# Cross-attention and quantised FFN: last gated tile and last down tile in halves, maxima tile by tile, first rounded batch in single tiles

**Trace summary.** One profiled execution on the slowest core, in us unless ns is written; L12 is line 12 of the kernel. 1 busy time (PEld: TensorE's weight loads), 2 busy tenths in 40 slices (PEclk: granted clock), 3 DMA queues, 4 the chain that ended last, 5 costly groups with the idle time before them and its releaser, 6 DMA issues. The chain is left out here.

```text
span 541.4 us, 7345 instructions
## 1 busy us (share of the span) xinstructions
PE 526.0 (97%) x2450; PEld 344.7 (64%) x2450; DVE 438.0 (81%) x808; ACT 300.2 (55%) x449; POOL 149.7 (28%) x101
## 2 busy tenths in 40 slices
PE   7889999999999999999999999999999999999996
PEld 6767788888888888888888444444444444344442
DVE  5687998979889799797678687778878777699984
ACT  4675674756557566575423645554554543976610
POOL 3369256745466455564231000000000000000000
PEclk9999999999999999999999999999999999999999
DMA  8925559695685966952467529578301102779774
GB/s 269 267 88 136 153 180 173 180 240 175 176 147 176 234 170 173 166 175 78 99 89 179 217 62 329 215 179 268 107 10 39 39 0 71 298 290 401 258 254 157
DMA packets 77600, 93.61 MB, mean 173 GB/s; under 512 B 36096, under 2 KB 54528, under 8 KB 75008
## 3 DMA queue, kind: packets, MB, share of 16 engines
q1 hardware_dynamic: 77568, 93.21, 62.4%
HBM read 59.77 MB, written 25.43 MB: 157 GB/s over the span
## 5 line engine op out<-in xcount | busy, mean ns | idle before, releaser
L1302 PE MATMUL gu<-hid,gu_T 128*128 128x512 f16 x504 | 112.9, 379 | 0.0
L1302 PEld LDWEIGHTS gu<-hid,gu_T 128*128 128x128 f16 x504 | 49.3, 98 | 59.5
L1119 ACT ACTIVATE hid<-gu,gu_mul 128x512 f32<-128x512 f32 x64 | 43.9, 686 | 56.1 <-PE gu L1302 48.1
L1211 DVE SCALAR_TENSOR_TENSOR hid<-gu,gu_mul,hid 128x512 f32 (+1 forms) x64 | 47.8, 748 | 30.0 <-PE gu L1302 18.2
L858 PE MATMUL mm<-wm_hi,p_hi 128*128 128x512 f32 x128 | 52.7, 412 | 1.8 <-DVE wm_lo L566 1.8
L1219 DVE TENSOR_REDUCE hmax<-hid 128x1 f32 (+2 forms) x48 | 53.2, 1120 | 0.7 <-DVE hid L1211 0.7
L858 PE MATMUL mm<-g_hi,c_hi 128*128 128x512 f32 x128 | 49.9, 390 | 1.7 <-issue 1.7
L858 PE MATMUL mm<-cT_hi,qT_hi 128*128 128x512 f32 x128 | 50.6, 395 | 0.7 <-DVE cT_lo L560 0.7
L1149 ACT ACTIVATE h<-hid,inv 128x1024 int8<-128x1024 f32 (+3 forms) x31 | 43.5, 1480 | 13.4 <-DVE gu_T L1248 13.4
L448 ACT ACTIVATE probs<-probs,nmax 128x512 f32<-128x512 f32 x32 | 23.1, 721 | 49.8 <-DVE nmax L617 49.7
L860 PE MATMUL mm<-wm_hi,p_lo 128*128 128x512 f32 x128 | 50.2, 393 | 0.0
(11 more groups left out here) (151 smaller groups left out, 1021.9 us busy)
## 6 DMA issues: line engine op xcount, KB each, us to landing
h_dram<-hid SPq DMA_DIRECT2D x3, 2816.0 KB, 9.3
hid<-h_dram SPq DMA_DIRECT2D x3, 2816.0 KB, 12.4
cb<-in_ctx_dram SPq DMA_DIRECT2D x28, 256.0 KB, 7.9
cx<-in_ctx_dram SPq DMA_DIRECT2D x7, 1024.0 KB, 10.4
x<-in_x_dram SPq DMA_DIRECT2D x5, 1024.0 KB, 6.2
x_dram<-x SPq DMA_DIRECT2D x20, 256.0 KB, 2.5
xq<-x_dram SPq DMA_DIRECT2D x5, 1024.0 KB, 10.5
x<-x_dram SPq DMA_DIRECT2D x5, 1024.0 KB, 4.9
```

What stands on the lines that cost most here:

```text
L1119: nc.scalar.activation(silu[SILU_AT[i]], gu[2 * (i % 3)][:], ACT.Silu, scale=gu_mul[:, 0, i:i + 1]).then_inc(silu_done, 1)
L1211: nc.vector.scalar_tensor_tensor(hid[:, b % SLOTS, i * L:(i + 1) * L], gu[2 * (i % 3) + 1][:], gu_mul[:, 1, i:i + 1], silu[SILU_AT[i]], AL ...
L1302: last = nc.tensor.matmul(gu[2 * (i % 3) + g][:], gu_T[:, g, h, i * P:(i + 1) * P], xT[p][:, h, :], start=h == 0, stop=h == T - 1)
```

**Old kernel.**

| | us |
|---|---|
| Time, median of 3 runs (540.52 to 540.85) | 540.55 |
| Profiled execution, its own time | 543.3 |
| Span of the profiled execution | 541.4 |
| TensorE matmul (PE) busy | 526.0 (97%) |
| VectorE (DVE) busy | 438.0 (81%) |
| ScalarE (ACT) busy | 300.2 (55%) |

**Reference program.**

```python
def _act_fake_quant(x, clip_factor):
    scale = jax.nn.sigmoid(clip_factor) * jnp.max(jnp.abs(x)) / QMAX   # one maximum over the whole tensor
    return jnp.clip(_ste_round(x / scale), -QMAX - 1.0, QMAX) * scale
...
xq = _act_fake_quant(x, clip_x[0])
gate = jnp.einsum('bsh,ih->bsi', xq, _weight_fake_quant(w_gate))
up = jnp.einsum('bsh,ih->bsi', xq, _weight_fake_quant(w_up))
h = _act_fake_quant(jax.nn.silu(gate) * up, clip_down[0])
return jnp.einsum('bsi,hi->bsh', h, _weight_fake_quant(w_down))
...
x = x + _L0_ffn_ref(_layernorm(x, axis=-1), ...)
```

**Patch.** The last gated tile of the last batch is computed in two halves of 256 columns, each half of gate and up in banks of its own, and SiLU, product and maximum follow by halves; in the last batch tiles 8 and 9 are reduced singly, and the others in pairs directly behind their second tile. The first rounded batch goes in pieces of one tile (tile 0 by halves, as before) and then of two. The last output tile is computed, scaled, added and stored in two halves of 256 columns, in two banks.

```diff
+            LAST_MAXED = ((0, 2, 1), (2, 4, 3), (4, 6, 5), (6, 8, 7), (8, 9, 8), (9, 10, 9))
+            HALVES = (slice(0, L // 2), slice(L // 2, L))
             PIECES = ((0, 1), (1, 3), (3, 6), (6, NI))
+            FIRST_PIECES = ((1, 2), (2, 3), (3, 4), (4, 5), (5, 7), (7, 9), (9, NI))
...
@@ block.sync
-                            for t in range(T):
+                            for t in range(T - 1):
                                 sp.wait_ge(y_added, T * s + t + 1)
                                 sp.dma_start(out_t[batch2[s]][:, t, :], ring[s % 4][:, t, :]).then_inc(stored[s % 4], 16)
+                            for h in range(2):
+                                sp.wait_ge(y_added, T * B + h)
+                                sp.dma_start(out_t[batch2[s]][:, T - 1, HALVES[h]],
+                                             ring[s % 4][:, T - 1, HALVES[h]]).then_inc(stored[s % 4], 16)
...
@@ block.scalar
+                            if last and i == NI - 1:
+                                act.wait_ge(hidden, NI * b + i - 1)
+                                for h in range(2):
+                                    act.wait_ge(gate_done, NI * B + h)
+                                    nc.scalar.activation(silu[SILU_AT[i]][:, HALVES[h]],
+                                                         gu[2 * ((i - 2 * h) % 3)][:, 0:L // 2], ACT.Silu,
+                                                         scale=gu_mul[:, 0, i:i + 1]).then_inc(silu_done, 1)
+                                continue
...
+                        if s == 0:
+                            for half in HALVES:
+                                nc.scalar.activation(h8[:, 0, half], hid[:, slot2(0), half], ACT.Copy,
+                                                     scale=inv[:, 1:2]).then_inc(h_rounded, 1)
-                        for k, (a, b) in enumerate(PIECES):
+                        for k, (a, b) in enumerate(PIECES if s else FIRST_PIECES):
                             if s:
-                                act.wait_ge(h_int, pieces(s - 1, k))
+                                act.wait_ge(h_int, pieces(s - 1, k) if s > 1 else first_tiles(b))
...
@@ block.vector
+                    def last_hidden(h):
+                        i, bank = NI - 1, gu[2 * ((NI - 1 - 2 * h) % 3) + 1]
+                        dve.wait_ge(silu_done, NI * B + h)
+                        dve.wait_ge(up_done, NI * B + h)
+                        nc.vector.scalar_tensor_tensor(hid[:, (B - 1) % SLOTS, i * L:(i + 1) * L][:, HALVES[h]],
+                                                       bank[:, 0:L // 2], gu_mul[:, 1, i:i + 1],
+                                                       silu[SILU_AT[i]][:, HALVES[h]], ALU.mult, ALU.mult).then_inc(hidden, 1)
...
+                            if last and i == NI - 1:
+                                for h in range(2):
+                                    last_hidden(h)
+                                    dve.wait_ge(hidden, NI * b + NI + h)
+                                    nc.vector.tensor_reduce(hmax[:, NM + h:NM + h + 1],
+                                                            hid[:, b % SLOTS, i * L:(i + 1) * L][:, HALVES[h]], AX_X,
+                                                            ALU.max, apply_absolute_value=True).then_inc(hmaxed, 1)
+                                continue
...
+                    def finish_last():
+
+                        s = B - 1
+                        for t in range(T - 1):
+                            scale(s, t)
+                            add(s, t)
+                        for h, bank in enumerate((yb[2 * T - 1], yb[0])):
+                            dve.wait_ge(down_done, T * B + h)
+                            dve.wait_ge(y_added, T * s + 1)
+                            part = yd[:, 0, HALVES[h]]
+                            nc.vector.tensor_tensor(part, bank[:, 0:D // 2], d_mul[:, HALVES[h]], ALU.mult).then_inc(y_scaled, 1)
+                            r = ring[s % 4][:, T - 1, HALVES[h]]
+                            dve.wait_ge(y_scaled, T * B + h)
+                            nc.vector.tensor_tensor(r, part, r, ALU.add).then_inc(y_added, 1)
...
@@ block.tensor
+                        if i == NI - 1 and static(b, B - 1):
+                            for half in range(2):
+                                if half:
+                                    pe.wait_ge(hidden, NI * b + i - 1)
+                                for g, done in enumerate((gate_done, up_done)):
+                                    for h in range(T):
+                                        last = nc.tensor.matmul(gu[2 * ((i - 2 * half) % 3) + g][:, 0:L // 2],
+                                                                gu_T[:, g, h, i * P:(i + 1) * P], xT[p][:, h, HALVES[half]],
+                                                                start=h == 0, stop=h == T - 1)
+                                    last.then_inc(done, 1)
+                            return
...
+                            if s == B - 1 and t == T - 1:
+                                break
...
+                    def last_down():
+
+                        pe.wait_ge(y_scaled, T * (B - 1))
+                        for h, bank in enumerate((yb[2 * T - 1], yb[0])):
+                            for i in range(NI):
+                                last = nc.tensor.matmul(bank[:, 0:D // 2], hq[1][:, i, (T - 1) * P:T * P],
+                                                        wd_T[:, i, HALVES[h]], start=i == 0, stop=i == NI - 1)
+                            last.then_inc(down_done, 1)
```

More of the change, by code:

```diff
@@ L940, in ffn, with first_tiles @@
             MAXED = ((0, 2, 4), (2, 4, 5), (4, 6, 7), (6, 8, 8), (8, NI - 1, NI - 1), (NI - 1, NI, NI - 1))
+            LAST_MAXED = ((0, 2, 1), (2, 4, 3), (4, 6, 5), (6, 8, 7), (8, 9, 8), (9, 10, 9))
             NM = len(MAXED)
+            HALVES = (slice(0, L // 2), slice(L // 2, L))
             PIECES = ((0, 1), (1, 3), (3, 6), (6, NI))
             NP = len(PIECES)
+            FIRST_PIECES = ((1, 2), (2, 3), (3, 4), (4, 5), (5, 7), (7, 9), (9, NI))
+            NF = len(FIRST_PIECES) + 2
+            assert len(LAST_MAXED) == NM
             def pieces(s, k):
-                return NP * s + k + 2
+                return NF + NP * (s - 1) + k + 1
+            def first_tiles(b):
+                return 2 + sum(lo < b for lo, _ in FIRST_PIECES)
             with ExitStack() as ctx:
@@ L985, in ffn @@
                 spare = sb("spare", [P, 1], F32)
-                hmax = sb("hmax", [P, NM + 1], F32)
+                hmax = sb("hmax", [P, NM + 3], F32)
                 gu = [*(pb(f"gu{i}", [P, 512], F32) for i in range(4)), zt[0], zt[1]]
@@ L1068, in load_residual @@
                         sp.dma_start(ring[s % 4][:], x1_dram[batch2[s]].rearrange("p (t d) -> p t d", t=T)).then_inc(r_in[s % 4], 16)
-                    sp.wait_ge(hidden, NI * B)
+                    sp.wait_ge(hidden, NI * B + 1)
                     load_residual(2)
@@ L1074, in _ @@
                         if s < SPILL:
-                            sp.wait_ge(h_rounded, pieces(s, NP - 1))
+                            sp.wait_ge(h_rounded, NF + NP * s)
                             sp.dma_start(hid[:, slot2(s), :], h_dram[s]).then_inc(slot_back[s], 16)
@@ L1083, in _ @@
                         else:
-                            for t in range(T):
+                            for t in range(T - 1):
                                 sp.wait_ge(y_added, T * s + t + 1)
                                 sp.dma_start(out_t[batch2[s]][:, t, :], ring[s % 4][:, t, :]).then_inc(stored[s % 4], 16)
+                            for h in range(2):
+                                sp.wait_ge(y_added, T * B + h)
+                                sp.dma_start(out_t[batch2[s]][:, T - 1, HALVES[h]],
+                                             ring[s % 4][:, T - 1, HALVES[h]]).then_inc(stored[s % 4], 16)
                     for i in range(3):
                         sp.wait_ge(stored[i], 32)
-                    sp.wait_ge(stored[3], 16 * (T + 1))
+                    sp.wait_ge(stored[3], 16 * (T + 2))
                 @block.gpsimd
@@ L1094, in _ @@
                     gp.wait_ge(hrun, B)
-                    nc.gpsimd.partition_all_reduce(top[:], hmax[:, NM:NM + 1], P, ALL_MAX).then_inc(top_all, 1)
+                    nc.gpsimd.partition_all_reduce(top[:], hmax[:, NM + 2:NM + 3], P, ALL_MAX).then_inc(top_all, 1)
                     gp.wait_ge(top_all, 1)
@@ L1140, in round_hidden @@
                             act.wait_ge(slot_back[s - SLOTS], 16)
-                        for k, (a, b) in enumerate(PIECES):
-                            if s:
-                                act.wait_ge(h_int, pieces(s - 1, k))
[L1144 to L1148, removed]
+                        if s == 0:
[3 more added lines that the diff above has]
+                        for k, (a, b) in enumerate(PIECES if s else FIRST_PIECES):
```

(37 more changed lines are left out.)

**Estimate beforehand.** The end was taken to be set by a chain of waits through VectorE, ScalarE and TensorE at the last batch's end, first down batch and last tile: -0.5 + 0.6 - 0.9 = -0.8 us, so 539.8 us, range 539.0 to 540.7.

**Outcome.** The kernel needs nearly the same time, 0.35% less.

The change makes the kernel faster: 538.64 us against 540.54 us in the same rounds (20 runs each), ratio 0.9965 with a 95% interval of 0.9955 to 0.9974, which is 1.4 to 2.4 us. The forecast was 539.8 us, range 539.0 to 540.7.

The account below looks back on a forecast made before the run.

Parts of the forecast that it names:

- The chain to the last maximum: End of the last batch's last gated tile: single maxima and half products and maxima end the chain 0.5 us earlier.
- more pauses like the 0.54 us one: Last gated tile on VectorE: further pauses like that before the old 0.69 us maximum could eat the 0.5 us gain.
- The first rounded batch: Four more ScalarE pieces: TensorE ends it about 1.1 us earlier, then waits in the second batch; net 0.6 us later.
- The last tile: Last down tile: scale and add on 256 columns, third tile's add gone from the end; gain 0.9 us.
- The condition that products of half width cost half: Last down tile: the 0.9 us gain was forecast provided half-width products cost half.
- The strongest way to slower: Half-width products at whole-width pace add up to 2.4 us at the end, about 542.0 us; slower overall: chance 0.05.

**Why the prediction came out too small.**

The main cause of the outcome is the last output tile. Put alone into the kernel before, it ends the span 1.35 us earlier, counted from the maximum over all columns of the seventh batch, the last event ahead of the changed work (102.72 to 101.37 us). The earlier last maximum adds 0.76 us, and the small first pieces take 0.57 us back. Together that is -1.54 us; the changed kernel's trace has -1.52. The median difference is 1.9 us, with an interval of 1.4 to 2.4, and the fastest runs of the two kernels differ by 1.63 us (539.78 and 538.15). What lies between 1.52 and 1.9 is not resolved by these runs.

- **The chain to the last maximum was put at -0.5 us; it is -0.76.** This term was sized too small. The single maximum ahead of the last tile lets its products start 0.57 us earlier (16.82 us before, 16.25 after), much as forecast. The other 0.19 us comes behind that start: from there to the last maximum it took 2.00 us before and 1.81 after. The prediction had the two halves total no more than the old pair of product and maximum, and feared more pauses like the 0.54 us one ahead of the old last maximum. But the halves are the shorter ones only because the old pair held that pause: with a whole last tile and no pause inside, the pair took 1.62 and 1.63 us in two runs.

  And the pause did not eat the gain, it left the changed kernel's last steps. With early single maxima but a whole last tile, a 0.43 us pause stood ahead of the last product, and the gain was 0.43 us. With eleven single maxima and no halves it fell ahead of tile 8's product, and the last maximum started at 18.02 us, level with the changed kernel's 18.06. Each time it stood ahead of the 17th product or maximum of the batch. In the changed kernel that is the first half product, ahead of which the maximum of tile 9 is still running, so VectorE does not stand idle there. That the pause runs hidden under that maximum is read from its place, not shown: the chain has 0.54 us there without a wait, but 0.36 us ahead of tile 8's product too. So the maxima and the place of the pause make this gain; half-width arithmetic isn't needed for it.

- **The first rounded batch was forecast to gain 1.1 us at TensorE and to hand it back with 0.6 us more; the cost came out as forecast, at 0.57 us.** TensorE started the second batch 1.61 us earlier, 0.76 of it from the earlier maximum, so the pieces brought 0.85 us rather than 1.1. It then stood for 1.26 us until the second batch's last piece was cast. With the old pieces put back into the changed kernel, that piece was cast 0.74 us earlier after the last maximum, the same products ran without a wait and ended at 40.47 us instead of 41.04, and the span ended 0.55 us earlier. A start that is ahead of the feeding engine is worth nothing: ScalarE spent four more fixed costs, and its last piece, not TensorE, sets the end of the second batch.

- **The last tile was put at -0.9 us; up to the last add it is -1.01.** From the last product to the last add it took 1.91 us before and 0.90 after. The order of the adds alone brought 0.47 us of that (1.44 us instead of 1.91), the half width the other 0.54. The condition that products of half width cost half held: the two halves of the tile, 22 products of 256 columns, took 2.41 us, against 11 x 0.216 = 2.37 us for the whole ones. The strongest way to slower, products of half width at whole pace, did not come about; with 2.4 us more it would have been 542.2 us rather than the 542.0 named.

- **The last store had no term in the sum; it is worth -0.35 us.** This step failed outright: the prediction stopped at the last add and counted nothing for what follows. That took 2.59 us before and 2.24 us after. With the last tile stored whole in the otherwise changed kernel it was 2.56 us, so the size of the last transfer (256 or 128 KB) makes about 0.3 us of it. The Trainium skill, "DMA: Bandwidth & Descriptors", section "Anatomy of one DMA — SWDGE (gpsimd) path", fits a DMA issued by GpSimd by about 2.0 us fixed plus bytes over 436 KB per us. Carried over to these stores, which SyncE issues, 128 KB less would be an estimated 0.30 us, and the 0.32 us measured here agrees.

The sum failed by these three sizes, 0.26 + 0.11 + 0.35 us. With them as measured it comes to -1.5 us, or 539.0 us, the lower end of the range, which reached down no further, as if all of them could not fall on one side. The median of 538.64 us lies another 0.4 us lower, and that rest stays open. A gain of over 0.2% was given a chance of 0.28; it was 0.35%.

**What to carry to other kernels.**

Follow the end through the last transfer: what waits for the last store gets shorter with that store (about 0.3 us here for 128 KB less), and an add that belongs to another tile may sit in the tail. Ahead of a faster start, ask which engine feeds the batch behind it: each piece carries ScalarE's fixed cost (0.19 us net here), and what is spent on the first batch is missing in the second; without the small first pieces the changed kernel's span ended 0.55 us earlier, so a change made of several parts is worth measuring part by part. Where the start of a kernel scatters by more than the change is worth, count positions in both traces from the last event that the change doesn't touch.

**What the runs showed of the hardware.**

A VectorE instruction on two elements took 5.01 us in the kernel before and 1.28 us after, far from the change, in the attention. The timeline around it, VectorE and GpSimd, before:

```profile
47.91 5.07 POOL L380 TENSOR_TENSOR x<-x,bias 128x512 f32<-128x512 f32 x4
...
47.99 5.01 DVE L700 TENSOR_SCALAR expc<-expc 128x2 f32<-128x2 f32 x1 [2.25 <-ACT expc L546]
```

and after:

```profile
47.21 6.04 POOL L380 TENSOR_TENSOR x<-x,bias 128x512 f32<-128x512 f32 x4
...
47.27 1.28 DVE L700 TENSOR_SCALAR expc<-expc 128x2 f32<-128x2 f32 x1 [2.25 <-ACT expc L546]
```

Either it gets through behind the first of GpSimd's four adds (done at 48.55, the first add at 48.52), or only behind the fourth (47.99 + 5.01 = 53.00, GpSimd done at 52.98). Three of the eight profiled executions here had the long wait, and their seventh batch's maximum came at 437.28 to 438.68 us; the other five had the short one and came at 435.03 to 436.74. The Trainium skill, "SBUF — State Buffer", section "Who interferes with whom", has VectorE and GpSimd share a pair of ports under an exclusive lock, which a VectorE instruction in a two-port mode, open to `tensor_scalar`, contends for and whoever issues first holds for a whole instruction; waits that end with a GpSimd add agree with it. That this is part of what scatters the times of one and the same kernel fits these positions, but is not shown: no run went without the overlap, and the two groups come within 0.54 us of each other.

Second, VectorE's pause of 0.43 to 0.48 us ahead of its 17th product or maximum of the last batch, after its waits were over: it stood ahead of the last maximum, of the last product and of tile 8's product in three kernels, and each of them was the 17th. What makes it stays open.

Third, an increment of a semaphore that stands as an instruction of its own between a product and the maximum that waits for it (`dve.sem_inc(passed, 1)`) goes with a gap of 0.16 us; where the changed kernel's halves have none, the maximum starts 0.04 us behind the product (452.45 + 0.47 to 452.96).
